# Row maxima of an attention handled by half groups of 512 queries, with 32 instead of 48 units of maxima ahead of the first step

### Which function is being tuned?

```python
q = (x @ Wq.T).reshape(B, S, H, hd);  k, v alike      # B=4, S=1024, H=16, hd=8
q = q * cos - jnp.roll(q, 1, axis=-1) * sin;  k alike
scores = jnp.einsum('bhqd,bhkd->bhqk', q, k) / math.sqrt(hd)
attn = jax.nn.softmax(scores, axis=-1)
ctx = jnp.einsum('bhqk,bhkd->bhqd', attn, v)
```

### Which lines change?

The maxima are joined, split, turned and sent by half groups: 16 units, that is 4 tiles or 512 queries, instead of 32 units and 1024 queries. There are 32 half groups h. The tiles for it are half as wide (128x16 instead of 128x32; the turn makes 48 rows instead of 96; each row DMA has 3 KB instead of 6). Before step 0 only half group 0 (16 units) and again 16 units of lead are done, 32 units instead of 48; step s does units 32+2s and 33+2s, and the last unit falls into step 239. The join of half group h falls into step 8h-9 (that of h = 1 ahead of step 0), its turn into step 8h-5. PE turns half group 0 after 4 further units (TURN_LEAD) and not right behind the 16. PE waits for rows at the start of every 8 steps instead of every 16, and ACT's copy of the maxima has a further wait, for the row DMAs of two half groups earlier. On SP the rows of the second half of each group come behind the load of the operands of group g+2 and ahead of the clears and of the weights.

```diff
+HALVES = 2 * NG
+HT = NT // 2
+HALF_UNITS = GH * HT
 UNITS = GH * NT
+TURN_LEAD = 4
 def negated_in(s):
-    g = (s + 5) // STEPS
-    return g if (s + 5) % STEPS == 0 and 0 < g < NG else None
+    h = (s + 5) // NT
+    return h if (s + 5) % NT == 0 and 0 < h < HALVES else None
 def units(s):
-    first = UNITS + LEAD + 2 * s
+    first = HALF_UNITS + LEAD + 2 * s
 def split_in(s):
-    return last // UNITS if last is not None and last % UNITS == UNITS - 1 else None
+    return last // HALF_UNITS if last is not None and last % HALF_UNITS == HALF_UNITS - 1 else None
 (SP)
-                    sp.dma_start(q_set[g % SETS][row:row + 3, head // 2, :],
-                                 max_rows[g % 2][head * 3 * NT:(head + 1) * 3 * NT, :]
+                    sp.dma_start(q_set[g % SETS][row:row + 3, head // 2, c * BANK:(c + 1) * BANK],
+                                 max_rows[h % 2][head * 3 * HT:(head + 1) * 3 * HT, :]
                                  ).then_inc(rows_in[g % SETS], 16)
             negated_rows(0)
             sp.wait_ge(k["parts_stored"], 16 * 2 * len(TERMS))
+            negated_rows(1)
             for g in range(1, NG):
                 clear_slots((g - 1) * per_group, per_group)
                 if g == 8:
                     load_weights()
-                negated_rows(g)
-                if g + SETS - 1 < NG:
+                for c in range(2):
+                    negated_rows(2 * g + c)
+                    if c or g + SETS - 1 >= NG:
+                        continue
                     sp.wait_ge(set_used, g)
                     load_set(sp, k, g + SETS - 1)
 (PE)
-                if s % STEPS == 0 and place == 0:
-                    pe.wait_ge(rows_in[g % SETS], 16 * GH * (g // SETS + 1))
+                if s % NT == 0 and place == 0:
+                    pe.wait_ge(rows_in[g % SETS], 16 * GH * (2 * (g // SETS) + c + 1))
-            for n in range(UNITS):
+            for n in range(HALF_UNITS + TURN_LEAD):
                 max_scores(n)
             turn_negated(0)
-            for n in range(UNITS, UNITS + LEAD):
+            for n in range(HALF_UNITS + TURN_LEAD, HALF_UNITS + LEAD):
                 max_scores(n)
 (ACT)
+                if h >= 2:
+                    act.wait_ge(rows_in[(h - 2) // 2 % SETS], 16 * GH * (2 * ((h - 2) // 2 // SETS) + h % 2 + 1))
 (DVE)
-            for n in range(UNITS):
+            for n in range(HALF_UNITS):
                 take_max(n)
             join_halves(0)
-            for n in range(UNITS, UNITS + LEAD):
+            for n in range(HALF_UNITS, HALF_UNITS + LEAD):
                 take_max(n)
+            join_halves(1)
```

More of the change, by code:

```diff
@@ L474, in beside @@
     found = []
-    if (g := negated_in(s)) is not None:
-        found.append(("negated", g))
+    if (h := negated_in(s)) is not None:
+        found.append(("negated", h))
     if (chunk := turned_in(s)) is not None:
@@ L525, in attend @@
         probs = sb("probs", [P, RING, GH, BANK])
[L526 to L530, removed]
+        half_max = [sb(f"half_max{i}", [P, 2, GH, HT]) for i in range(2)]
+        row_max = sb("row_max", [P, GH, HT])
+        max_rest = sb("max_rest", [P, GH, HT])
+        max_parts = [sb(f"max_parts{i}", [P, GH, 3, HT], BF16) for i in range(2)]
+        max_rows = [sb(f"max_rows{i}", [GH * 3 * HT, P], BF16) for i in range(2)]
         ctx_t = [sb(f"ctx_t{i}", [P, BANK]) for i in range(2)]
@@ L559, in _, with negated_rows @@
         def _(sp):
[L560 to L562 removed]
+            def negated_rows(h):
+                g, c = h // 2, h % 2
+                sp.wait_ge(slot_taken, SLOT["negated", h] + 1)
                 for head in range(GH):
                     row = ROW_TILE * (head % 2) + TERM_ROWS
[L565 to L566 removed]
+                    sp.dma_start(q_set[g % SETS][row:row + 3, head // 2, c * BANK:(c + 1) * BANK],
+                                 max_rows[h % 2][head * 3 * HT:(head + 1) * 3 * HT, :]
                                  ).then_inc(rows_in[g % SETS], 16)
@@ L616, in norm_ctx, with split_max @@
                                    .to_broadcast([P, 4, GH, HD]), ALU.mult).then_inc(r.ctx_ready, 1)
-            def split_max(g):
-                top, out = row_max, max_parts[g % 2]
-                pool.wait_ge(row_max_ready, g + 1)
+            def split_max(h):
+                top, out = row_max, max_parts[h % 2]
+                pool.wait_ge(row_max_ready, h + 1)
                 pool.tensor_copy(out[:, :, 0, :], top[:]).then_inc(max_step, 1)
@@ L677, in _ @@
             split_max(0)
+            split_max(1)
             for s in range(ALL_STEPS):
@@ L734, in add_ctx, with turn_negated @@
                 ins.then_inc(ctx_added, 1)
[L736 to L740, removed]
+            def turn_negated(h):
+                bank = bank_of(("negated", h))
+                pe.wait_ge(max_parts_ready, h + 1)
+                pe.transpose(bank[:].bitcast(BF16)[0:GH * 3 * HT, 0:P],
+                             max_parts[h % 2][:].rearrange("p h c t -> p (h c t)"),
                              k["ident16"][:]).then_inc(slot_ready, 1)
@@ L821, in copy_turned, with copy_negated @@
                 act.copy(turned[chunk % 2][:], ps_scores[n % BANKS_S][:]).then_inc(slot_taken, 1)
-            def copy_negated(g):
-                n = SLOT["negated", g]
+            def copy_negated(h):
+                n = SLOT["negated", h]
                 act.wait_ge(slot_ready, n + 1)
-                act.copy(max_rows[g % 2][:],
-                         ps_scores[n % BANKS_S][:].bitcast(BF16)[0:GH * 3 * NT, 0:P]).then_inc(slot_taken, 1)
+                if h >= 2:
+                    act.wait_ge(rows_in[(h - 2) // 2 % SETS], 16 * GH * (2 * ((h - 2) // 2 // SETS) + h % 2 + 1))
+                act.copy(max_rows[h % 2][:],
+                         ps_scores[n % BANKS_S][:].bitcast(BF16)[0:GH * 3 * HT, 0:P]).then_inc(slot_taken, 1)
             def step(s):
@@ L875, in take_max, with join_halves @@
                 dve.wait_ge(max_scores_ready, n + 1)
-                dve.reduce_max(half_max[g % 2][:, c, 2 * u:2 * u + 2, tile],
+                dve.reduce_max(half_max[tile // HT % 2][:, c, 2 * u:2 * u + 2, tile % HT],
                                ps_max[n % 2][:].rearrange("p (r n) -> p r n", r=2), axis=AX.X).then_inc(max_taken, 1)
[L879 to L884, removed]
+            def join_halves(h):
+                dve.wait_ge(max_taken, HALF_UNITS * (h + 1))
+                if h:
+                    dve.wait_ge(max_parts_ready, h)
+                dve.tensor_tensor(row_max[:], half_max[h % 2][:, 0], half_max[h % 2][:, 1],
                                   ALU.max).then_inc(row_max_ready, 1)
@@ L899, in step @@
                     invert_sums(chunk)
-                if (g := split_in(s)) is not None:
-                    join_halves(g)
+                if (h := split_in(s)) is not None:
+                    join_halves(h)
             def route_piece(s, place):
```

### Where does the old version spend its time?

How to read it: one execution, slowest core, us unless ns; L and a number is a source line. 1 busy time by engine, 2 the same in 40 slices (tenths; PEclk the granted TensorE clock), 3 DMA queues, 4 the chain that set the end, 5 groups by cost and what they waited for, 6 DMA issues and landing times. The chain is left out here.

```text
span 1063.4 us, 18004 instructions
## 1 busy us (share of the span) xinstructions
PE 880.5 (83%) x5934; PEld 354.1 (33%) x5934; DVE 801.1 (75%) x1077; ACT 724.0 (68%) x1580; POOL 358.8 (34%) x662
## 2 busy tenths in 40 slices
PE   3346448999999989989998989998998769988972
PEld 1223001222222312222221222231222168988972
DVE  3896798999999898899989799989870125632366
ACT  0043005888888888888888878888888846555641
POOL 2242200000000135216025405303622527578873
PEclk9767557999999999999999999999999989999996
DMA  4036412044043000035100001100000112122443
GB/s 129 0 144 240 178 53 83 2 165 151 16 165 128 10 31 29 3 105 145 33 32 2 31 2 50 52 2 31 2 1 2 40 44 64 52 66 77 145 122 108
DMA packets 57050, 72.69 MB, mean 68 GB/s; under 512 B 9505, under 2 KB 37665, under 8 KB 56961
## 3 DMA queue, kind: packets, MB, share of 16 engines
q1 hardware_dynamic: 52416, 62.21, 17.9%
q0 software_dynamic: 4544, 9.35, 2.5%
HBM read 30.08 MB, written 41.06 MB: 67 GB/s over the span
## 5 line engine op out<-in xcount | busy, mean ns | idle before, releaser
L876 DVE TENSOR_REDUCE half_max<-ps_max 128x2 f32<-128x1024 f32 x512 | 600.8, 1218 | 67.3 <-PE ps_max L694 58.0
L809 ACT ACTIVATE probs<-ps_scores 128x512 f32<-128x512 f32 x1024 | 539.0, 603 | 93.8 <-PE ps_scores L715 92.2
L728 PE MATMUL ps_ctx<-probs,v_grp 128*32 128x512 f32 x2048 | 273.6, 606 | 0.7 <-ACT probs L809 0.7
L715 PE MATMUL ps_scores<-q_set,k_set 51*128 51x512 bf16 x1024 | 257.3, 387 | 15.9 <-ACT probs L809 12.1
L694 PE MATMUL ps_max<-k_set,q_set 48*128 48x512 bf16 x1024 | 192.8, 402 | 58.2 <-DVE half_max L876 45.1
L715 PEld LDWEIGHTS ps_scores<-q_set,k_set 51*128 51x128 bf16 x1024 | 68.5, 93 | 324.9 <-ACT probs L809 301.7
L1528 ACT ACTIVATE hid<-ps_up,w_tile 128x128 f32<-128x128 f32 x312 | 89.3, 369 | 55.7 <-PE ps_up L1694 55.6
L694 PEld LDWEIGHTS ps_max<-k_set,q_set 48*128 48x128 bf16 x1024 | 50.4, 95 | 165.0 <-DVE half_max L876 150.8
L1493 POOL DMA_INDIRECT y_rows<-y,y_to x78 | 91.6, 1174 | 39.4 <-DVE y L1565 23.8
L1694 PE MATMUL ps_up<-slots_t,w_tile 128*128 128x128 f32 x624 | 86.4, 283 | 6.7 <-DVE w_tile L1559 6.5
L1565 DVE TENSOR_TENSOR y<-ps_down,w_tile 128x128 f32<-128x128 f32 x78 | 22.7, 292 | 91.2 <-PE ps_down L1704 78.4
(11 more groups left out here) (197 smaller groups left out, 649.3 us busy)
## 6 DMA issues: line engine op xcount, KB each, us to landing
slots<-zero_rows SPq DMA_DIRECT2D x43, 387.0 KB, 5.8
q_terms<-parts SPq DMA_DIRECT2D x24, 256.0 KB, 2.5
k_terms<-parts SPq DMA_DIRECT2D x24, 256.0 KB, 3.2
q_set<-q_terms SPq DMA_DIRECT2D x32, 192.0 KB
k_set<-k_terms SPq DMA_DIRECT2D x32, 192.0 KB
slots_in<-slots SPq DMA_DIRECT2D x78, 64.5 KB, 1.9
rows<-y_rows SPq DMA_DIRECT2D x16, 256.0 KB, 4.9
w_all<-in_we SPq DMA_DIRECT2D x1, 2048.0 KB, 11.3
```

The source lines that it names most:

```text
L715: pe.matmul(bank[:], k_set[g % SETS][operand, u, tile * P:(tile + 1) * P], q_set[g % SETS][operand, u, c * BANK:(c + 1) * BANK], start=Tru ...
L728: ins = pe.matmul(ps_ctx[32 * head:32 * head + 32, :], v_grp[g % 2][:, tile, head, :], probs[:, s % RING, head, :], start=tile == 0, stop= ...
L809: act.activation(probs[:, s % RING, place, :], ps_scores[n % BANKS_S][:], ACT.Exp, scale=float(HD) ** -0.5).then_inc(slot_taken, 1)
L876: dve.reduce_max(half_max[g % 2][:, c, 2 * u:2 * u + 2, tile], ps_max[n % 2][:].rearrange("p (r n) -> p r n", r=2), axis=AX.X).then_inc(ma ...
```

### How long did it take before?

| What | Value |
|---|---|
| Median of 3 runs (lowest, highest) | 1066.39 us (1064.64 to 1068.37) |
| Profiled execution: its time, its span | 1065.34 us, 1063.4 us |
| From the span's start to the first unit of maxima on PE | 108.0 us |
| Units ahead of step 0, to the first `add_ctx` | 108.0 to 172.0 us |
| Steps 0 to 255 | 172.0 to 850.2 us |
| Rest of the attention, and experts | 850.2 to 1063.4 us |
| Busy share of the span: PE, DVE, ACT, POOL | 83%, 75%, 68%, 34% |
| Mean granted clock of PE | 0.929 |

### What was predicted before the run?

DVE was taken to pace the stretch ahead of step 0, the ring of three PSUM banks the steps. Terms -20.4 + 7.1 + 2.4 + 1.5 = -9.4 us gave 1055.9 or 1057.0; forecast 1056.5, range 1051.5 to 1061.5.

### Faster or slower?

The kernel now needs 1.1% less time.

The changed kernel takes 1055.02 us (median of 4 runs, 1054.47 to 1055.59); before took 1066.7 us in 4 runs. The ratio is 0.9891, with a 95% interval of 0.9873 to 0.991. The forecast was 1056.5 in 1051.5 to 1061.5. The profiled execution took 1055.59 us, its span 1053.8.

The account below looks back on a forecast made before the run.

Parts of the forecast that it names:

- Term 1: Ahead of step 0: 16 units fewer and no idle time at the join bring everything behind 20.4 us earlier.
- Term 2: In the steps: 16 more turns, 13 at 0.5 us and 3 in DVE-paced steps at 0.2, 7.1 us lost.
- Joins: On DVE, just behind the end of even chunks' steps: the joins hide in DVE's slack and cost nothing.
- third rival: Joins cost DVE time where DVE paces: 16 x 0.19 = 3.0 us more, 1059.5 us; chance 0.08.
- The sign that I had named for it: Chunks 1, 3 and 5 still at 20.3 us would show that joins are free.
- Term 3: Steps 232 to 239 (chunk 29), which had no maxima before, now hold them: 2.4 us lost.
- Term 4: On SP's queue: the rows of group 8 land late behind the loads of the weights, once, 1.5 us lost.
- Free turns: In the steps: turns of half size cost nothing, 1049.5 us; chance 0.08.
- Late rows: Row DMAs land late for every half group, PE waiting 31 times; 1087 us at 1 us each; chance 0.04.
- Step 0 not forward: Ahead of step 0: rows of half group 0 are held up, so step 0 waits; some 1066 us; chance 0.04.

### Why was the prediction right?

The direction, the range and the mechanism held. The largest term came out within 0.1 us, the second was 1.8 us too large, and the smallest, of 1.5 us, did not appear.

- *Term 1*, 20.4 us gained: measured 20.5, and by experiment 18.3 for the 16 units and 2.2 for the turn behind four further ones. PE's work ahead at 1.2 GHz and the landing of the rows stayed covered.
- *Term 2*, 7.1 us lost: measured 5.35, and 5.34 by leaving the turns out. The 0.49 of a turn is right in ten chunks (0.46 to 0.50). In the steps that DVE paces I took 0.2, and it is 0.0 in the chunks with the norm (10, 18, 26) and 0.17 in those with the router (12, 20, 28), which I had not counted among them. In chunk 10 steps 83 and 84 took 2.75 and 2.64 us before and take 3.02 and 2.39 now, nearly the same sum: PE had waited for DVE there. Step 84 before, and steps 83 and 84 after:

```profile
388.46 0.39 PE L694 MATMUL ps_max<-k_set,q_set 48*128 48x512 bf16 x2 [0.51 <-DVE half_max L876]
388.68 0.38 PE L715 MATMUL ps_scores<-q_set,k_set 51*128 51x512 bf16 x2
388.99 1.06 PE L728 MATMUL ps_ctx<-probs,v_grp 128*32 128x512 f32 x8
```

```profile
368.79 0.24 PE L748 MATMUL ps_scores<-ident,max_parts 128*48 128x128 bf16 x1
...
369.28 1.06 PE L737 MATMUL ps_ctx<-probs,v_grp 128*32 128x512 f32 x8
...
371.12 0.39 PE L703 MATMUL ps_max<-k_set,q_set 48*128 48x512 bf16 x2 [0.23 <-DVE half_max L887]
371.35 0.39 PE L724 MATMUL ps_scores<-q_set,k_set 51*128 51x512 bf16 x2
371.67 1.06 PE L737 MATMUL ps_ctx<-probs,v_grp 128*32 128x512 f32 x8
```

  The turn makes step 83 longer, and in step 84 PE's wait for DVE falls from 0.51 to 0.23 us. This is the step of the working that was mis-sized.
- *Joins* at nothing: right, and the third rival did not come about. The sign that I had named for it can't show this: chunks 1, 3 and 5 are unchanged at 20.32 us, but they held a join before the change too. The new joins fall behind the odd chunks (the first at 194.87 us) and so into the even ones, and those are back at 19.81 us, joins and all, when only the turns are left out. The rule of the Trainium skill behind the rival (VectorE: DVE Perf Modes, The DRAIN you can't avoid) has the next operation wait for the pipe to empty. The rows ahead of step 0 don't show that: the join runs from 132.43 to 132.61 and the reduce behind it starts at 132.52, so the join takes 0.09 us of DVE's time and not 0.18.
- *Term 3*, 2.4 us: measured 2.41.
- *Term 4*, 1.5 us: nothing. The rows of group 8 were ready to go at 480.36 and went:

```profile
479.55 0.43 SPq L587 DMA_DIRECT2D w_down<-in_we  x1
480.38 2.98 SPq L570 DMA_DIRECT2D q_set<-max_rows  x4
```

  The last weights are issued at 479.98, 16.8 us after the first at 463.20, and not 19.1: their issue was itself slower before. Chunk 15, which would hold the wait, takes 20.32 us. The reckoning that SP would be 1.9 us late took a duration of issue from one surrounding into another. The mechanism is there, as the kernel with every turn a step later shows, but here it had 0.4 us to spare.
- *Free turns* (first rival): refuted by leaving them out. *Late rows* (fourth): no wait for a row DMA on PE in the changed kernel; one step later they begin. The Trainium skill gives its 2 us under that heading (DMA: Bandwidth & Descriptors, Anatomy of one DMA) for DMAs that GpSimd issues. These rows go out from SP, and no run here measures that figure for them; the measured 1.1 us run from the end of the last issue to PE's release. *Step 0 not forward* (fifth): it came 19.8 us earlier.

The sum with measured terms is -20.5 + 5.35 + 2.4 = -12.7 us, against -9.4 forecast and -11.7 between the medians. The terms were 3.3 us too careful, and the stages outside the change drifted by 3.1 us the other way, so it is luck that the forecast from the profiled execution, 1055.9, came within 0.3 us of 1055.6. The same drift breaks one of the signs: the experts were to take 213 us within 1 us and took 215.6.

### What carries over to other kernels?

When a stage waits for a reduction over a whole group before a pipeline can start, ask for the smallest part that the first consumer needs: the gain is the lead that shrinks (18 us here), the price is the fixed cost of each hand-over (0.49 us in most chunks, 5.3 us for all 16), and halving the data did not halve that. A hand-over cost 0 to 0.2 us in the chunks where PE already waited for DVE, so count the steps of each kind. Before a lead is cut further, look at what stands ahead of the small operations in every queue they pass: here POOL's modulate and scatters made a cut of 4 units cost 46 us in the steps, and still 7 after they were moved by one step. The scatters had shown in no wait of PE before.

### What did the hardware show that I had not expected?

- PE's granted clock fell to 1.2 GHz in the middle of full steps, in some executions of one program and not in others, and then stayed there to the end of the steps although PE was busy for 2.74 of 3 us: from 802 to 845 us a step took 3.69 instead of 2.39, 15 us in all. What sets it off is open. The kernel with 48 units ahead had one execution in ten at 1085 instead of 1070 us; it has no profile, so whether that is the same is open.
- One wait of PE of 1.95 us was followed by a granted clock of 0.50 and cost 1.5 us on top of itself.
- The first chunk, with the same instructions, took 19.4 to 20.7 us: in the shortest the granted clock was 1.00 some 3 us behind the first `add_ctx`, in the longest some 6 us behind it.
- Row DMAs of 3 KB are issued as slowly as those of 6 KB were, four in 2.95 us. They released PE 1.1 us after the last issue, and 1.6 us after it where they stood behind the loads of the weights (DMA share 0.84 from 486 to 488 us).
